# Splitting the gate and up projections into two sweeps over the hidden blocks, the first interleaved with the layer norm that feeds them

## The edit

The gate and up projections become two sweeps over the 24 hidden blocks. The first does tb 0 alone and starts after four tiles of the layer norm; the other 12 tiles are emitted one per two hidden blocks inside it, with their square roots, normalizations and transposes batched by four. The second sweep does tb 1 to 3. The weight pairs are loaded once per sweep: 48 pairs in place of 24. Gate and up alternate by tb instead of four gate groups and then four up groups. x1_buf has four slots instead of two, and the transposes are issued by SyncE instead of ScalarE. The load of wdT_sb begins after the first sweep.

```diff
-        x1_buf = e2(nc.sbuf_tensor("x1_buf", [P, 2, D], F32))
+        x1_buf = e2(nc.sbuf_tensor("x1_buf", [P, 4, D], F32))
...
-        for t_i in range(NT_OWN + 1):
-            if t_i < NT_OWN:
-                l2_grpA(t_i)
-            if t_i >= 1:
-                l2_grpB(t_i - 1)
-        s_flush()
...
+        def l2_sqrt(g):
+            def fsq(s, g=g, wv=rec[("x1", 4 * g + 3)]):
                 s.wait_ge(sv.h, wv)
...
+                s.activation(out=sqv_all[:, 4 * g:4 * g + 4],
+                             in_=mvb2_all[:, 4 * g:4 * g + 4, 1],
+                             func=AF.Sqrt, scale=c_sc127[:], bias=c_b127[:]
+                             ).then_inc(ss.h, 1)
...
+        def l2_grpB(g):
+            def fvrc(v, g=g):
+                v.wait_ge(ss.h, rec[("sq3g", g)])
+                i = v.reciprocal(out=rsig_all[:, 4 * g:4 * g + 4],
+                                 in_=sqv_all[:, 4 * g:4 * g + 4])
...
+            for t_i in range(4 * g, 4 * g + 4):
...
+                    if t_i >= 2:
+                        w = rec[("xtr", t_i - 2)]
+                        v.wait_ge(w[0].h, w[1])
+                    i = v.tensor_scalar(out=xn2_bf[:, par, :],
...
+                    sy.dma_start_transpose(
+                        out=xn2T[:, :, t_i * P:(t_i + 1) * P],
+                        in_=xn2_bf[:, par, :]).then_inc(sem.h, 16)
+                block.sync(ftr)
...
+        for t_i in range(4):
+            l2_grpA(t_i)
+        l2_sqrt(0)
+        l2_grpB(0)
...
-        def ffn_wload(hb):
+        def ffn_wload(k):
+            sem = dwP[k % 2]
+            par = k % 2
+            hb = k % HC
+            w_war = wpar_rd.get(par, 0)
...
+        def ffn_group(k, hb, tb, slot, w4=None):
...
+            wpar_rd[par] = st.n
...
+        ffn_wload(0)
+        ffn_wload(1)
+        l2n = 4
+        for hb in range(HC):
+            ffn_group(hb, hb, 0, hb % 2,
+                      w4=(rec[("xtr4", 0)] if hb == 0 else None))
+            if hb + 2 < HC:
+                ffn_wload(hb + 2)
+            if hb % 2 == 1 and l2n < NT_OWN:
+                l2_grpA(l2n)
+                if l2n % 4 == 3:
+                    l2_sqrt(l2n // 4)
+                    l2_grpB(l2n // 4)
+                l2n += 1
+        s_flush()
...
+        ffn_wload(HC)
+        ffn_wload(HC + 1)
         wdT_part(0)
...
+            k = HC + hb
+            for tb in (1, 2, 3):
+                ffn_group(k, hb, tb, tb,
+                          w4=(rec[("xtr4", tb)] if hb == 0 else None))
+            if k + 2 < 2 * HC:
+                ffn_wload(k + 2)
```

More of the change, by code:

```diff
@@ L749, in build_program @@
         st62 = e2(nc.sbuf_tensor("st62", [P, 2, 12], F32))
-        mvb2 = e2(nc.sbuf_tensor("mvb2", [P, 2, 2], F32))
-        sqv2 = e2(nc.sbuf_tensor("sqv2", [P, 2, 1], F32))
-        rsig2 = e2(nc.sbuf_tensor("rsig2", [P, 2, 1], F32))
+        mvb2_all = e2(nc.sbuf_tensor("mvb2_all", [P, NT_OWN, 2], F32))
+        sqv_all = e2(nc.sbuf_tensor("sqv_all", [P, NT_OWN], F32))
+        rsig_all = e2(nc.sbuf_tensor("rsig_all", [P, NT_OWN], F32))
         def l2_s0(s):
@@ L803, in l2_grpA, with fv1 @@
         def l2_grpA(t_i):
-            c, par = t_i // 2, t_i % 2
-            w_sq = rec.get(("sq3", t_i - 2), 0)
-            def fv1(v, t_i=t_i, c=c, par=par, w_sq=w_sq):
+            c, par, sl = t_i // 2, t_i % 2, t_i % 4
+            def fv1(v, t_i=t_i, c=c, par=par, sl=sl):
                 w = rec[("l2chunk", c)]
                 v.wait_ge(w[0].h, w[1])
-                v.wait_ge(sv.h, sv_l2s)
-                if w_sq:
-                    v.wait_ge(ss.h, w_sq)
+                if t_i == 0:
+                    v.wait_ge(sv.h, sv_l2s)
                 i = v.tensor_scalar(out=ln_tmp[:, par, :],
@@ L819, in fv1 @@
                 v.wait_ge(sv.h, sv.n)
-                if t_i >= 2:
-                    w = rec[("x1_dma", t_i - 2)]
+                if t_i >= 4:
+                    w = rec[("x1_dma", t_i - 4)]
                     v.wait_ge(w[0].h, w[1])
-                i = v.tensor_tensor(out=x1_buf[:, par, :], in0=ln_tmp[:, par, :],
+                i = v.tensor_tensor(out=x1_buf[:, sl, :], in0=ln_tmp[:, par, :],
                                     in1=xs2[:, c % 2, t_i % 2, :], op=ALU.add)
@@ L826, in fv1 @@
                 v.wait_ge(sv.h, sv.n)
-                v.bn_stats(out=st62[:, par, 0:6], in_=x1_buf[:, par, 0:512])
+                v.bn_stats(out=st62[:, par, 0:6], in_=x1_buf[:, sl, 0:512])
                 i = v.bn_stats(out=st62[:, par, 6:12],
-                               in_=x1_buf[:, par, 512:1024])
+                               in_=x1_buf[:, sl, 512:1024])
                 vinc(sv, i)
                 v.wait_ge(sv.h, sv.n)
-                i = v.bn_aggr(out=mvb2[:, par, :], in_=st62[:, par, :])
+                i = v.bn_aggr(out=mvb2_all[:, t_i, :], in_=st62[:, par, :])
                 vinc(sv, i)
@@ L835, in l2_grpA, with fdma2 @@
             rec[("x1", t_i)] = sv.n
-            def fdma2(s, t_i=t_i, par=par, wv=sv.n):
+            def fdma2(s, t_i=t_i, sl=sl, wv=sv.n, w_self=dtm[t_i % 2].n):
                 s.wait_ge(sv.h, wv)
+                s.wait_ge(dtm[t_i % 2].h, w_self)
                 s.dma_start(out=x1_d.rearrange("(q p) d -> q p d", p=P)[t_i],
-                            in_=x1_buf[:, par, :]).then_inc(dtm[t_i % 2].h, 16)
+                            in_=x1_buf[:, sl, :]).then_inc(dtm[t_i % 2].h, 16)
             s_add(fdma2)
@@ L843, in l2_grpA @@
             rec[("x1_dma", t_i)] = (dtm[t_i % 2], dtm[t_i % 2].n)
[L845 to L852, removed]
             if t_i % 2 == 1:
@@ L856, in l2_grpA @@
                     l2_chunk(c + 2)
[L858 to L863, removed]
-                vinc(sv, i)
[L865 to L890, removed]
@@ L892, in build_program @@
-        for t_i in range(NT_OWN + 1):
-            if t_i < NT_OWN:
-                l2_grpA(t_i)
-            if t_i >= 1:
-                l2_grpB(t_i - 1)
-        s_flush()
[L899 to L907, removed]
+        def l2_sqrt(g):
+            def fsq(s, g=g, wv=rec[("x1", 4 * g + 3)]):
+                s.wait_ge(sv.h, wv)
+                s.activation(out=sqv_all[:, 4 * g:4 * g + 4],
+                             in_=mvb2_all[:, 4 * g:4 * g + 4, 1],
+                             func=AF.Sqrt, scale=c_sc127[:], bias=c_b127[:]
+                             ).then_inc(ss.h, 1)
+            s_add(fsq)
+            ss.n += 1
+            rec[("sq3g", g)] = ss.n
@@ new lines, in l2_grpB, with fv2b, ftr @@
+        def l2_grpB(g):
[3 more added lines that the diff above has]
+                                 in_=sqv_all[:, 4 * g:4 * g + 4])
+                vinc(sv, i)
+            block.vector(fvrc)
+            rc_n = sv.n
+            for t_i in range(4 * g, 4 * g + 4):
+                par, sl = t_i % 2, t_i % 4
+                def fv2b(v, t_i=t_i, par=par, sl=sl, rc_n=rc_n):
+                    v.wait_ge(sv.h, rc_n)
+                    if t_i >= 2:
+                        w = rec[("xtr", t_i - 2)]
+                        v.wait_ge(w[0].h, w[1])
+                    i = v.tensor_scalar(out=xn2_bf[:, par, :],
+                                        in0=x1_buf[:, sl, :],
+                                        scalar1=mvb2_all[:, t_i, 0:1],
+                                        scalar2=rsig_all[:, t_i:t_i + 1],
+                                        op0=ALU.subtract, op1=ALU.mult)
+                    vinc(sv, i)
+                block.vector(fv2b)
+                rec[("xn2", t_i)] = sv.n
+                sem_tr = dtp[t_i % 2]
+                def ftr(sy, t_i=t_i, par=par, sem=sem_tr,
+                        wv=rec[("xn2", t_i)], w_self=sem_tr.n):
+                    sy.wait_ge(sv.h, wv)
+                    sy.wait_ge(sem.h, w_self)
+                    sy.dma_start_transpose(
+                        out=xn2T[:, :, t_i * P:(t_i + 1) * P],
+                        in_=xn2_bf[:, par, :]).then_inc(sem.h, 16)
+                block.sync(ftr)
+                sem_tr.n += 16
+                rec[("xtr", t_i)] = (sem_tr, sem_tr.n)
+            rec[("xtr4", g)] = (dtp[0].n, dtp[1].n)
@@ L911, in build_program @@
         wdT_r = wdT_d.rearrange("(c p) d -> p c d", p=P)
-        def ffn_wload(hb):
[L914 to L917, removed]
+        slot_rd = {}
+        sb_rd = {}
+        wpar_rd = {}
+        def ffn_wload(k):
[3 more added lines that the diff above has]
+            w_war = wpar_rd.get(par, 0)
+            first = (k <= 1)
             def f(gp, hb=hb, sem=sem, par=par, w_war=w_war, first=first):
@@ L939, in ffn_wload, with ftg, ftu, fsl @@
             sem.n += 32
-            rec[("wload", hb)] = (sem, sem.n)
+            rec[("wload", k)] = (sem, sem.n)
+        def ffn_group(k, hb, tb, slot, w4=None):
+            par = k % 2
+            def ftg(t, k=k, tb=tb, slot=slot, w4=w4,
+                    war=slot_rd.get(("g", slot), 0)):
+                w = rec[("wload", k)]
+                t.wait_ge(w[0].h, w[1])
```

(68 more changed lines are left out.)

## The computation

```python
x = x + _layernorm(attn(_layernorm(x)))       # first half of the kernel
x = x + _layernorm(ffn(_layernorm(x)))        # second half

def ffn(x):                                   # DIM 1024, HIDDEN 3072, weights int32
    gate = einsum('bsd,hd->bsh', x, w_gate / 127)
    up   = einsum('bsd,hd->bsh', x, w_up / 127)
    return einsum('bsh,dh->bsd', silu(gate) * up, w_down / 127)
```

## Where the time went without the edit

| | before |
|---|---|
| time, median of 3 runs | 1384.88 us (1381.67 to 1410.43) |
| profiled execution: its time / span of the slowest core | 1387.46 us / 1385.9 us |
| TensorE busy (share of the span) | 1176.0 us (85%) |
| gate matmuls, L976: busy; idle before them | 175.6 us; 104.2 us, of it 103.4 us until DMA xn2T<-xn_bf |
| up matmuls, L987: busy; idle before them | 169.8 us; 1.0 us |
| down matmuls, L1080: busy; idle before them | 165.1 us; 1.8 us |
| wg_sb and wu_sb loads: issues each | 24 and 24, median 5.0 and 5.6 us to landing |

### Profiler output for the unedited kernel

How to read it: one execution, slowest core, us unless ns; L and a number is a source line. 1 busy time by engine, 2 the same in 40 slices (tenths; PEclk the granted TensorE clock), 3 DMA queues, 4 the chain that set the end, 5 groups by cost and what they waited for, 6 DMA issues and landing times.

```text
span 1385.9 us, 14304 instructions; the slowest of 8 cores (1366.3 to 1385.9 us)
## 1 busy us (share of the span) xinstructions
PE 1176.0 (85%) x5169; PEld 513.1 (37%) x5274; DVE 373.3 (27%) x620; ACT 213.5 (15%) x343; POOL 73.0 (5%) x92
## 2 busy tenths in 40 slices
PE   0798887869999999999999111699999999999997
PEld 0233332323444444444444000244444444444443
DVE  2243433301121112111211458321212121233443
ACT  0111111211122212221221100111111111100000
POOL 0011110000000000000000100011111111000000
PEclk9999998989999999999999655799999999999999
DMA  9755665761223322332222899734545437123332
GB/s 192 157 115 137 147 135 136 164 122 34 46 46 69 69 46 50 66 69 46 54 61 46 171 217 308 130 31 46 76 46 77 46 31 92 22 86 101 112 91 91
DMA packets 230389, 131.01 MB, mean 95 GB/s; under 512 B 204720, under 2 KB 204720, under 8 KB 230320
## 3 DMA queue, kind: packets, MB, share of 16 engines
q1 hardware_dynamic: 83488, 67.16, 19.2%
q0 software_dynamic: 57744, 29.37, 15.9%
q10 hardware_dynamic: 89088, 33.57, 11.5%
HBM read 92.31 MB, written 25.17 MB: 85 GB/s over the span
## 4 chain that ended last, share of the span: by engine, by line
PE 79%; DMA 11%; DVE 5%; issue 2%; ACTq 2%; ACT 1%; DVEq 0%; SPq 0%
PE ps_pv L650 16%; PE ps_q L543 16%; PE ps_u L987 12%; PE ps_d L1080 12%; PE ps_g L976 12%; PE ps_s L256 6%; DMA xnT_sb<-xn_bf 6%; PE ps_e L305 3%; DMA x_sc<-x_buf 3%; DMA xs<-x 1%; PE ps_s L252 1%; PE ps_pv L427 1%; DVE x_buf L823 1%; ACTq L883 1%; ACTq L278 1%
## 5 line engine op out<-in xcount | busy, mean ns | idle before, releaser
L976 PE MATMUL ps_g<-xn2T,wg_sb 128*128 128x512 bf16 x752 | 175.6, 389 | 104.2 <-DMA xn2T<-xn_bf 103.4
L543 PE MATMUL ps_q<-s_FM,ebuf 128*128 128x512 bf16 x1001 | 224.1, 381 | 9.9 <-DMA ebuf<-e_sc 8.7
L650 PE MATMUL ps_pv<-s_tok,PT_sb 128*128 128x512 bf16 x1004 | 224.0, 381 | 2.2 <-DVE g_bc L493 1.2
L987 PE MATMUL ps_u<-xn2T,wu_sb 128*128 128x512 bf16 x753 | 169.8, 381 | 1.0 <-issue 0.2
L1080 PE MATMUL ps_d<-wdT_sb,h_act 128*128 128x512 bf16 x753 | 165.1, 379 | 1.8 <-DVE h_act L1010 1.0
L976 PEld LDWEIGHTS ps_g<-xn2T,wg_sb 128*128 128x128 bf16 x768 | 76.2, 100 | 199.6 <-issue 112.8
L543 PEld LDWEIGHTS ps_q<-s_FM,ebuf 128*128 128x128 bf16 x1024 | 100.3, 98 | 131.2 <-issue 12.2
L650 PEld LDWEIGHTS ps_pv<-s_tok,PT_sb 128*128 128x128 bf16 x1024 | 100.4, 98 | 123.3 <-issue 3.6
L1010 DVE SCALAR_TENSOR_TENSOR h_act<-silu_b,ps_u 128x512 bf16<-128x512 f32 x96 | 66.1, 688 | 267.8 <-PE ps_u L987 266.0
L256 PE MATMUL ps_s<-wspT_sb,xnT_sb 128*128 128x512 bf16 x502 | 136.7, 418 | 0.5 <-issue 0.2
L987 PEld LDWEIGHTS ps_u<-xn2T,wu_sb 128*128 128x128 bf16 x768 | 75.5, 98 | 91.9 <-issue 2.2
(11 more groups left out here) (67 smaller groups left out, 427.7 us busy)
## 6 DMA issues: line engine op xcount, KB each, us to landing
xs<-x SPq DMA_DIRECT2D x24, 1024.0 KB, 6.2
x_sc<-x_buf ACTq DMA_DIRECT2D x16, 512.0 KB, 6.7
xs<-x_sc SPq DMA_DIRECT2D x16, 512.0 KB, 4.3
out<-out_b SPq DMA_DIRECT2D x16, 512.0 KB, 5.1
wg_sb<-wgT POOLq DMA_DIRECT2D x24, 256.0 KB, 5.0
wu_sb<-wuT POOLq DMA_DIRECT2D x24, 256.0 KB, 5.6
wdT_sb<-wdT POOLq DMA_DIRECT2D x4, 1536.0 KB, 12.6
e_sc<-e_stage POOLq DMA_DIRECT2D x32, 128.0 KB, 2.4
```

The lines of the kernel that those rows point to most:

```text
L543: i = t.matmul(ps_q[:, slot, half * 512:(half + 1) * 512], ebuf[:, qt % 2, j, :], s_FM[:, j, qi * 1024 + half * 512: qi * 1024 + (half + 1 ...
L650: i = t.matmul(ps_pv2[:, nb * 512:(nb + 1) * 512], PT_sb[:, par, cb * P:(cb + 1) * P], s_tok[:, cb, nb * 512:(nb + 1) * 512], start=(cb == ...
L976: i = t.matmul(ps_g[:, tb, :], wg_sb[:, par, j, :], xn2T[:, j, tb * 512:(tb + 1) * 512], start=(j == 0), stop=(j == KC - 1))
L987: i = t.matmul(ps_u[:, tb, :], wu_sb[:, par, j, :], xn2T[:, j, tb * 512:(tb + 1) * 512], start=(j == 0), stop=(j == KC - 1))
```

## Forecast, written ahead of the run

First sweep bound by its weight loads: 815 + 165 + 12 + 249 = 1241, 33 us later, down projection unchanged. Forecast 1418 us, range 1370 to 1465; slower by over 2%: 0.58, within 2%: 0.33, faster: 0.09.

## Timing with the edit

Change in run time: +3.7%.

The changed kernel takes 1441.78 us (median of 10 runs), the kernel before 1385.43 us (10 runs beside them). The ratio is 1.0372, 95% interval 1.033 to 1.0414: 3.7% slower. (The ratio leaves out executions in which one die ran at a lower clock; the medians hold them, so they lie further apart, by 4.1%.)

The account below looks back on a forecast made before the run.

Parts of the forecast that it names:

- Start of the first gate group: TensorE's first gate group moves from 824.59 to about 815, since the first four tiles no longer wait for stores.
- First sweep bound by its loads: Gate and up, first sweep: weight loads take 137 us instead of 83; with tile traffic 197 fully added, 165 partly overlapped.
- 137 us for weights alone: First sweep: 24 weight pairs at 5.7 us each, from a DMA share of 0.41 of 40 us for 2.9 blocks.
- The strongest way to end not slower: First sweep: two slots' loads overlap, 5 us per block, tile traffic hides, third group doesn't wait; kernel about 1362 us.
- 60 us of tile transfers, partly hidden: First sweep: remaining tiles' loads, stores and transposes, about 60 us by queue shares, share the DMA; partly overlapped, sweep 165.
- Second sweep: Gate and up, second sweep: 1152 matmuls at 0.2165 us, 249 us, plus 12 us its third group waits for the last tiles.
- Sum: End of gate and up matmuls: 815 + 165 + 12 + 249 = 1241, 33 us later than before.

## Afterwards

### Why the prediction was right

The main cause of the slowdown is the second load of the weights: it bounds the first sweep. With 22 of that sweep's 24 pairs of loads left out and all else in place, the kernel took 1365.26 us (one run), against 1434.13 us for the changed kernel's profiled run and 1384.18 us for the kernel before; the sweep took 106 us instead of 174. So the rest of the change gains about 19 us by itself and the 22 pairs cost about 69.

The forecast was 1418 us within 1370 to 1465; the measured ratio on 1385.43 us is 1437 us. Term by term:

- **Start of the first gate group**, said to be 815: measured 817.7. VectorE no longer waits for stores in the first four tiles, as said. One store is still in the way: the square root stands on ScalarE behind the fourth tile's store, which waits for the second's, and starts at 798.85, 2.3 us after the last statistics.
- **First sweep bound by its loads**, 165 us between 137 (weights alone) and 197 (tile transfers fully added): measured 174. That the loads bound the sweep was right; that the sum came within 9 us is in part luck. Without the tiles' loads and stores it took 161 us, 24 more than the 137 for weights alone, and with them 13 us more, where the forecast had added 28: two errors that offset each other. Of the 174 us, four slots for the weights instead of two take away 28, leaving out the tiles' loads and stores takes away 13, and both together 54 (down to 120).
- **137 us for weights alone** came from the DMA's busy share per pair, 5.7 us. Without the tiles' loads and stores the sweep took 161 us with two slots and 120 us with four, and of the 120 only 6.4 us were waits for weights and 21.4 us waits for VectorE. Neither is 137: a busy share told the work of the transfers roughly and left out the round trip (block start, block done, issue, landing, next block in the slot), 13.4 us for two blocks in the rows read, 14.5 on average over the sweep.
- **The strongest way to end not slower** was a block every 5 us: a pair lands in 6.4 us, a block takes 3.5, two slots share that, and the sweep takes 120 us. This was the same round trip with 3.5 us for a block. In the trace a block behind a wait mostly takes 5 to 6 us, since TensorE's clock falls in the wait: 8 matmuls take 3.57 us behind it and 1.89 later, and the granted clock is 0.50 in a stretch of waiting (1.2 GHz), 1.00 in the second sweep (2.4 GHz) and 0.79 over the first. I had reckoned all matmuls at full clock. What this error cost is not settled: with 16 extra matmuls behind every second block the clock rose to 0.91, pairs landed in 7.4 instead of 7.0 us, the sweep was 5.6 us shorter, and the kernel's difference can't be measured (ratio 1.032, interval 1.0238 to 1.0402, against 1.0372).
- **60 us of tile transfers, partly hidden**: 13 us of loads and stores were felt with two slots and 26 with four, so "partly" was right. The 60 were somewhat high: in the sweep without reloads the queues that carry the tiles were busy 0.427 of 106 us, 45 us. And the DMA share of 1.19, which I had read as the tiles' alone, held the first two pairs of weights as well, whose loads took a median of 22.7 and 29.4 us to land. The Trainium skill says in "DMA: Bandwidth & Descriptors", Rules for kernel authors, that transfers issued from different engines run on the same 16 DMA engines and interleave. The trace agrees: the second load of a pair landed in a median of 7.0 us beside the tiles' loads, stores and transposes and in 5.9 us when the loads and stores were left out.
- **Second sweep** 249 us and 12 us of waiting ahead of its third group: 261, measured 264 (991.98 to 1256.17), with 5.91 us of wait there and 3.86 us for the sweep's first weights, which I had not listed; the rest of the difference to 249 is mostly matmuls below full clock behind these two waits.
- **Sum**: 1241 forecast for the end of the gate and up matmuls, 1256 measured, 9 us of the difference in the first sweep; before, 1208 forecast and 1211 measured. The forecast was 33 us of loss, the spans show 45.

What stays open: how the 54 us divide between the round trip and the tiles' loads and stores, since each costs more or less with the other gone; and what the half clock costs, above all when the loads are undisturbed. In the run with two slots and no loads and stores of tiles, where weights landed in 5.9 us, the sweep was still 161 us with most blocks behind a wait at the lower clock. Keeping TensorE busy was not tried there.

### What to carry to other kernels

Splitting a loop to start earlier means loading its operands again: before that, set the time of the work that one load serves (3.46 us here) against the round trip of a slot (use, issue, landing; about 14 us here) divided by the number of slots, and against the transfer itself (estimated from the DMA's busy share, 5.7 us). If the work per load is the smallest of them, the split sweep is load-bound, and the waits that it removes (45 us here) come back as waits for weights (64 us). More slots take away round trip but not transfers: four slots brought 1.0372 down to 1.0156, still slower than the kernel before, with 31.4 us of waits for weights left.

### What the runs showed of the hardware

- Asking for loads earlier made each land later: 15.5 us with four slots, 7.0 with two, 5.6 in a stretch with little else. So the landing time of a load is no constant to divide by the number of slots: of the 15.5 us about 10 are beyond what the load takes with little else.
- Leaving out the tiles' loads and stores changed the sweep twice as much with four slots (146 to 120 us) as with two (174 to 161).
- A higher TensorE clock did little for a load-bound sweep: with the granted clock at 0.91 instead of 0.79, 14 to 24 us were expected and 5.6 us came.
- Without reloads the next limit shows: in the batches of four tiles VectorE waits for transposes through two buffers (11.6 us without reloads) and holds up the products behind it; TensorE then waited 12.4 us, and 21.4 us with four slots and no loads and stores of tiles.
